# First mixture of experts: router weights of half the units spread by DMA, and second layers two pairs of units behind the first

## The chip, the core and the metric

The kernel runs on one core of a Trainium2 chip. The metric is the device time of one execution in microseconds (us). The kernel before took 1125.37 us, the median of three runs (1125.1 to 1126.29). The changed kernel computes the same outputs. The engines are TensorE (PE, with PEld for its weight loads), VectorE (DVE), ScalarE (ACT), GpSimd (POOL) and SyncE (SP), which here only issues DMAs.

## The reference, cut to what matters

Four sequences of 4128 tokens of 64 features (4096 from an image, 32 from text) pass through a dynamic convolution and a text embedding, an attention, a first mixture of experts, a retention layer and a second mixture. The change lies in the first mixture:

```python
logits = tokens @ router_w.T                      # 8 experts
probs = softmax(logits)
rw, re = top_k(probs, 2)                          # the best two
rw = rw / max(rw.sum(-1), 1e-12)
combine = zeros((N, 8)).at[arange(N), re].set(rw)
out = tokens
for e in range(8):
    h = gelu(tokens @ w1[e] + b1[e])              # 64 -> 64
    y = h @ w2[e] + b2[e]                         # 64 -> 64
    out = out + combine[:, e:e+1] * y
```

The kernel multiplies by `combine` before the second layer: it weighs `h` and sums the experts in PSUM, with the biases brought in by a matmul of `combine` with `b2`.

## The kernel before, in words

The tokens are 33 tiles of 128 positions for each of the four sequences. Three tiles make a group, so a group is 1536 tokens and there are NG = 11 groups. Features lie on partitions during the mixture: 64 partitions hold one sequence, 64 the next, and 384 columns (TW) hold the group's positions.

A group is worked off in U = 8 units. Unit u is chunk c = u // 4 (two of the four sequences) and expert pair e = u % 4. For each unit:

- TensorE runs the first layer (`hidden`, L539): two matmuls into banks 0 to 3 of PSUM, two units in turn.
- ScalarE applies GELU (`act`, L1331) from PSUM to `hact`, which has four buffers.
- TensorE spreads the unit's router weights over 64 partitions each (`spread`, L549): a one-hot matrix `pickM` times the transposed weights `combT`, into banks 4 and 5, which have no second buffer. The next spread waits until the weighing has read them.
- VectorE weighs (`weigh`, L1035): `hc` = `hact` times those banks, into one of four buffers.
- TensorE runs the second layer (`outputs`, L558) and sums it in bank 6. Ahead of the first pair of a chunk stands a matmul for the bias (`start_out`, L511).

When the four pairs of a chunk are in, ScalarE copies bank 6 to `obuf` (`evac_out`, L1306), TensorE transposes it back into bank 7 (`turn_back`, L503), and VectorE adds it to the hidden state (`add_chunk`, L1024). That last operation counts the semaphore `mh_added` up.

Bank 7 also serves the router of the group ahead: two transposes of its tokens (`turn`, L476, copied by ScalarE L1284), its logits (L489), and the transpose of its finished weights (`turn_comb`, L496), which ScalarE copies to `combT` (L1293). Top two and weights are some 20 small VectorE instructions (`top_two`, `weights`, L966 to L1015), strewn between the weighings.

The order is written out by hand, engine by engine, in a `step` of four parts v (TensorE) or k (VectorE, ScalarE) for each group; every engine works its list strictly in order, with semaphore waits between them. On TensorE, part v holds the first layers of units 2v and 2v+1 and the second layers of the pair before, 2v-2 and 2v-1. The step's last instruction on TensorE is `turn_comb` for the group ahead; below, a period is the time from one `turn_comb` to the next. The second mixture (L1076 on, phase "x") already spreads its weights by DMA: ScalarE copies the weights' 32 rows to `cT` (L1298), SyncE stores them to DRAM (L1574) and loads them back 64 times over into `cS` (L1581).

Of the kernel before, what the change touches and what calls it, by code (L numbers as in the profile page):

```python
# [24 lines left out]
P = 128  # L25
# [35 lines left out]
def build(nc, a, out, wd_dram, cb_dram):  # L61
    with ExitStack() as ctx:
# [84 lines left out]
        bias2H = sb("bias2H", [P, 2, P], F32R)  # L147
# [64 lines left out]
        with deep:  # L212
            lg = sb("lg", [P, 12, GT * E], F32, deep)
            rt = sb("rt", [P, 8, GT], F32, deep)
            comb = sb("comb", [P, GT * E], F32, deep)
            ztm = sb("ztm", [P, 2, 2, TW], F32, deep)
            combS = sb("combS", [P, GT, 32], F32R, deep)
            combT = sb("combT", [P, 2, TW], F32R, deep)
            zt = sb("zt", [P, 2, 2, TW], F32, deep)
            cT = sb("cT", [32, 2, TW], F32, deep)  # L220
# [3 lines left out]
            with experts:  # L224
                hact = sb("hact", [P, 4, 2, TW], F32, experts)
                hc = sb("hc", [P, 4, 2, TW], F32, experts)
                obuf = sb("obuf", [P, 2, TW], F32, experts)
# [18 lines left out]
        def gram_pe(pe):  # L246
# [90 lines left out]
            def back(j):  # L337
# [8 lines left out]
                if j == 19:  # L346
                    pe.wait_ge(S("mct_ready"), 1)
# [183 lines left out]
        def mix1_pe(pe):  # L531
# [20 lines left out]
            def outputs(g, par, u):  # L552
# [4 lines left out]
                for h in range(2):  # L557
                    mm = pe.matmul(ps[half[h], 6, 0:TW], fw2[:, e, :], hc[:, u % 4, h, :], start=False, stop=(e == 3), skip_group_check=True)  # L558
# [38 lines left out]
            spread(NG - 1, (NG - 1) % 2, U - 1)  # L597
# [325 lines left out]
        def deep_prep_p(p, link):  # L923
# [7 lines left out]
            spots = ident[:, :].rearrange("p (h c y) -> p h c y", h=2, c=2)  # L931
            for h in range(2):
                ins = p.tensor_tensor(pickH[:, h], spots[:, h, :, 0:E], spots[:, h, :, E:2 * E], ALU.add)
# [11 lines left out]
            link(p.tensor_copy(bias2H[:, :, :], bias2[:, :, :]))  # L945
            link(p.tensor_tensor(bias2S[:, :, :], bias2[:, :, :], bias2H[:, :, :].bitcast(F32), ALU.subtract))
            for r in range(0, P, 32):
                ins = p.tensor_copy(bias2S[r:r + 16, :, :], bias2H[r:r + 16, :, :])
            link(ins)
# [38 lines left out]
        def weights(v, ph, g):  # L988
# [8 lines left out]
            if ph == "x":  # L997
                if late(g, 1):
                    v.wait_ge(S("xct_mm"), g)
                cs = combS[:, :, :].rearrange("p (t q) x -> p t q x", t=TG)  # L1000
                cf = cs[:, :, 0].bitcast(F32)
                c3 = lambda n: lg[:, n, :].rearrange("p (t x) -> p t x", t=TG)
                link(v.tensor_tensor(cf, c3(2), c3(3), ALU.add))
                link(v.tensor_scalar(cs[:, :, 2], cf, 1.0, None, ALU.mult))
                v.tensor_tensor(cs[:, :, 1], cf, cs[:, :, 2].bitcast(F32), ALU.subtract)
                v.tensor_tensor(cs[:, :, 3], cf, cs[:, :, 2].bitcast(F32), ALU.subtract).then_inc(S("xcomb_ready"), 1)
                yield
                return
# [909 lines left out]
```

## Time and profile before

| | |
|---|---|
| median of three runs | 1125.37 us |
| the profiled execution | 1124.79 us, its span 1123.0 us |
| PE busy in the span | 979.7 us, 87% |
| DVE busy | 743.3 us, 66% |
| ACT busy | 440.1 us, 39% |
| POOL busy | 251.3 us, 22% |
| first mixture | from 405.0 to 624.5 us of the span |

The times in the rows are microseconds from the span's start. A bracket at a row's end is the time for which the engine was idle before it and what ended that. An entry with x8 covers several instructions in a row; TensorE's entries overlap slightly, so that the pace is read from one start to the next.

### The profile page before, as it was taken

Reading aid. Unit: us, or ns where it says so; the run is one execution under the profiler, and the core shown is the slowest. Engines: PE = TensorE matmul, PEld = TensorE weight load, DVE = VectorE, ACT = ScalarE, POOL = GpSimd, SP = SyncE. Lnnn points to the kernel's source line nnn. Section 1 sums busy time; section 2 is a strip of 40 time slices with the busy share of each in tenths; the row PEclk is TensorE's granted clock in tenths of the full one; section 3 lists DMA queues with packets and bytes.
Section 4 is the critical chain, followed back from the end, with each engine's and each line's share of the span. In section 5 each row is a group of like instructions: output and inputs, shape, how many; then the busy total and the mean of one; then the engine's idle time right before and its main releaser. Section 6 shows DMA issues by size and latency. Waiting matters only on the chain. (4 is left out here: it accounts for less than half of the span.)

```text
span 1123.0 us, 18062 instructions
## 1 busy us (share of the span) xinstructions
PE 979.7 (87%) x7190; PEld 582.8 (52%) x7190; DVE 743.3 (66%) x1375; ACT 440.1 (39%) x644; POOL 251.3 (22%) x172
## 2 busy tenths in 40 slices
PE   2689976699999988999997799999679999999996
PEld 0234445467776744545453477777534444444442
DVE  1799968744545567676767488888756676666651
ACT  1010035323333344444444123323245656566653
POOL 1000035144344350000001144344222221111100
PEclk9699989899999999999999799999889999999999
DMA  8976020000000000000000000000065555585554
GB/s 184 197 169 138 0 62 27 1 4 1 1 1 1 1 29 1 1 1 1 1 1 1 15 15 29 29 29 15 3 139 128 118 133 123 125 182 127 121 124 96
DMA packets 42178, 66.69 MB, mean 59 GB/s; under 512 B 30800, under 2 KB 32816, under 8 KB 40304
## 3 DMA queue, kind: packets, MB, share of 16 engines
q1 hardware_dynamic: 41600, 64.89, 25.8%
q8 instruction: 58, 0.95, 0.4%
q10 hardware_dynamic: 432, 0.59, 0.2%
q14 instruction: 24, 0.20, 0.1%
q0 software_dynamic: 64, 0.07, 0.0%
HBM read 60.14 MB, written 5.36 MB: 58 GB/s over the span
## 5 line engine op out<-in xcount | busy, mean ns | idle before, releaser
L425 POOL TENSOR_TENSOR ln_rs<-ln_ve,nhalf 128x12 f32<-128x12 f32 x44 | 100.6, 2287 | 317.5 <-DVE ln_ve L382 218.9
L1365 ACT ACTIVATE hc<-ps 128x768 f32<-128x768 f32 x176 | 133.0, 807 | 78.3 <-PE ps L613 78.0
L613 PE MATMUL ps<-zc,gw1x 64*64 64x384 f32 x1408 | 132.9, 493 | 9.2 <-DVE zc L1086 9.2
L624 PE MATMUL ps<-hc,gw 64*64 64x384 f32 x1408 | 129.2, 482 | 0.0
L1086 DVE SCALAR_TENSOR_TENSOR zc<-ztm,cS 128x768 f32<-128x768 f32 x88 | 99.8, 1149 | 41.1 <-DMA cS<-router_weights 37.3
L1035 DVE TENSOR_TENSOR hc<-hact,ps 128x768 f32<-128x768 f32 x88 | 83.8, 953 | 55.3 <-PE ps L549 34.2
L1644 PE MATMUL ps<-ring,ident 128*128 128x512 f32 x224 | 99.1, 603 | 5.5 <-DVE ring L1743 2.5
L888 DVE TENSOR_TENSOR zs<-sig,ps 128x768 f32<-128x768 f32 x44 | 41.9, 954 | 84.7 <-PE ps L323 67.9
L1331 ACT ACTIVATE hact<-ps,fb 128x768 f32<-128x768 f32 x88 | 74.4, 897 | 53.5 <-PE ps L539 53.5
L624 PEld LDWEIGHTS ps<-hc,gw 64*64 64x64 f32 x1408 | 53.8, 133 | 59.7 <-issue 55.6
L613 PEld LDWEIGHTS ps<-zc,gw1x 64*64 64x64 f32 x1408 | 50.1, 134 | 60.8 <-issue 58.9
L450 POOL TENSOR_TENSOR lnbuf<-hid,ln_mean 128x768 f32<-128x768 f32 x21 | 31.6, 1504 | 200.0 <-DVE ln_mean L438 199.8
L1644 PEld LDWEIGHTS ps<-ring,ident 128*128 128x128 f32 x224 | 43.1, 194 | 61.0 <-issue 52.5
L1459 POOL TENSOR_TENSOR rot<-rA,rB 128x512 f32<-128x512 f32 x33 | 48.4, 1467 | 100.7 <-DVE rB L1139 100.7
L323 PE MATMUL ps<-ztH,wmH 128*128 128x384 f32 x176 | 64.7, 368 | 4.0 <-DVE wmL L880 4.0
L558 PE MATMUL ps<-hc,fw 128*64 128x384 f32 x352 | 67.5, 504 | 0.3 <-DVE hc L1035 0.3
L539 PE MATMUL ps<-ztm,fw 64*128 64x384 f32 x352 | 64.0, 483 | 0.7 <-DVEq L920 0.7
L1249 ACT ACTIVATE sig<-ps,bgc 128x768 f32<-128x768 f32 x44 | 39.7, 902 | 60.6 <-PE ps L309 58.3
L1743 DVE TENSOR_TENSOR ring<-rows,wdyn 128x2048 f32<-128x2048 f32 x28 | 62.6, 2283 | 1.2 <-PE ps L1644 1.1
L323 PE MATMUL ps<-ztL,wmH 128*128 128x384 f32 x176 | 60.1, 341 | 0.0
L323 PE MATMUL ps<-ztH,wmL 128*128 128x384 f32 x176 | 59.7, 339 | 0.0
L421 ACT ACTIVATE lnbuf<-lnbuf 128x768 f32<-128x768 f32 x44 | 36.9, 840 | 39.1 <-DVE lnbuf L375 22.2
(238 smaller groups left out, 1696.9 us busy)
## 6 DMA issues: line engine op xcount, KB each, us to landing
cS<-router_weights SPq DMA_DIRECT2D x88, 384.0 KB, 8.7
rows<-in_x_rows_dram SPq DMA_DIRECT2D x24, 528.0 KB, 11.3
tabc<-in_tables_dram SPq DMA_DIRECT2D x11, 384.0 KB, 3.0
out_dram<-hid SPq DMA_DIRECT2D x8, 384.0 KB, 10.5
xch<-in_x_dram SPq DMA_DIRECT2D x2, 1024.0 KB, 10.2
lnbuf<-in_x_dram SPq DMA_DIRECT2D x2, 1024.0 KB, 21.6
wdyn<-dynamic_weights SPq DMA_DIRECT2D x8, 144.0 KB, 3.2
out_dram<-hid SPq DMA_DIRECT2D x4, 256.0 KB, 3.7
```

The costliest lines, as they stand in the source:

```text
L323: mm = pe.matmul(ps[:, 2 + 2 * (k % 2) + h, 0:TW], w[:, 2 * i + h, pair, P * mc:P * mc + P], z[:, g, pair, :], start=(n == 0), stop=(n == 5))
L425: p.tensor_tensor(ln_rs[:, par], ln_ve[:, par], nhalf[:, :], ALU.pow).then_inc(S(ph + "rs_ready"), 1)
L539: mm = pe.matmul(ps[:, 2 * (u % 2) + h, 0:TW], fw1[half[h], P * e:P * e + P], ztm[half[h], par, c, :], start=True, stop=True)
L558: mm = pe.matmul(ps[half[h], 6, 0:TW], fw2[:, e, :], hc[:, u % 4, h, :], start=False, stop=(e == 3), skip_group_check=True)
L613: mm = pe.matmul(ps[half[f], 2 * (u % 2) + h, 0:TW], gw1x[half[h], P * e + 64 * f:P * e + 64 * f + 64], zc[half[h], k, :], start=True, sto ...
L624: mm = pe.matmul(ps[half[h], ZX + r, 0:TW], gw2[half[r], e, :], hc[half[r], u % 4, h, :], start=(e == 0), stop=(e == 7), skip_group_check= ...
L1035: v.tensor_tensor(hc[:, u % 4], hact[:, u % 4], ps[:, 4:6, 0:TW], ALU.mult).then_inc(S("mhc_ready"), 1)
L1086: v.scalar_tensor_tensor(zc[:, k:k + 2, :], ztm[:, par, q // 4, :].unsqueeze(1).to_broadcast([P, 2, TW]), 1.0, cS[:, q // 4, e:e + 2, :], ...
L1331: s.activation(hact[:, u % 4], ps[:, b:b + 2, 0:TW], ACT.Gelu, bias=fb1[:, e:e + 1]).then_inc(S("mh_act"), 1)
L1365: s.activation(hc[:, u % 4], ps[:, b:b + 2, 0:TW], ACT.Relu).then_inc(S("xh_act"), 1)
L1644: mm = pe.matmul(ps[:, base + q, :], ident[:, :], ring[:, k % RING, 8 * q:8 * q + 8, :], start=(n == 0), stop=(n == NTERM - 1))
L1743: return v.tensor_tensor(buf, rows[:, u, i, :, j:j + WW], wdyn[:, u, 3 * i + j, :].unsqueeze(1).to_broadcast([P, CP, WW]), ALU.mult)
```

## The change

1. **Weights by DMA for units 4 to 7.** `spread` on TensorE stays for units 0 to 3 of each group. For units 4 to 7 SyncE stores `cT` to DRAM and loads it into a new tile `cM`, 64 partitions at a time, in two lots (`mcs_in0` for units 4 and 5, `mcs_in1` for 6 and 7) of four DMAs. `weigh` of these units reads `cM` in SBUF and not PSUM. `evac_comb` copies twice, `cT` first and then `combT`, as in the second mixture. The layout of `combS`, `pickM` and the bias matrix `bias2S` changes so that the first 32 rows hold the full weights.
2. **Second layers two pairs behind.** Part v on TensorE now holds the second layers of units 2v-4 and 2v-3. The copy, the transpose back and the addition of each chunk move later with them: chunk 0 of a group is now finished in the next step's first half.
3. **Six buffers for `hc`**, indexed over groups.

```diff
@@ spread (TensorE)
-                    pe.wait_ge(S("mct_ready"), g + 1)
-                if late(g, 1) or u >= 1:
+                    pe.wait_ge(S("mcx_ready"), g + 1)
+                if u >= 1:
                     pe.wait_ge(S("mhc_ready"), U * g + u)
+                elif late(g, 1):
+                    pe.wait_ge(S("mhc_ready"), U * (g - 1) + 4)
...
@@ step (TensorE)
                 for v in range(U // 2):
-                    if v:
+                    if v in (1, 2):
                         spread(g, par, 2 * v - 1)
-                    elif late(g, 1):
-                        spread(g - 1, 1 - par, U - 1)
                     hidden(g, par, 2 * v)
                     hidden(g, par, 2 * v + 1)
-                    spread(g, par, 2 * v)
+                    if v < 2:
+                        spread(g, par, 2 * v)
...
-                    if v == 3:
-                        if late(g, 1):
-                            pe.wait_ge(S("mh_added"), 2 * g)
-                        turn_back(pe, "m", g, 0)
-                    for u in (2 * v - 2, 2 * v - 1):
+                    for u in (2 * v - 4, 2 * v - 3):
...
+                        turn_back(pe, "m", g - 1, 0)
+                    if v == 2 and late(g, 1):
+                        pe.wait_ge(S("mh_added"), 2 * g - 1)
                         turn_back(pe, "m", g - 1, 1)
                     if v == 3 and ahead is not None:
-                        pe.wait_ge(S("mh_added"), 2 * g + 1)
+                        if late(g, 1):
+                            pe.wait_ge(S("mh_added"), 2 * g)
+                        else:
+                            pe.wait_ge(S("mlg_used"), ahead + 1)
                         turn_comb(pe, "m", ahead)
@@ weigh and step (VectorE)
-                v.wait_ge(S("mc_mm"), U * g + u + 1)
-                if late(g, 1) or u >= 4:
-                    v.wait_ge(S("my_mm"), U * g + u - 3)
-                v.tensor_tensor(hc[:, u % 4], hact[:, u % 4], ps[:, 4:6, 0:TW], ALU.mult).then_inc(S("mhc_ready"), 1)
+                if u < 4:
+                    v.wait_ge(S("mc_mm"), 4 * g + u + 1)
+                    spread = ps[:, 4:6, 0:TW]
+                else:
+                    v.wait_ge(S("mcs_in%d" % (u // 2 - 2)), 64 * (g + 1))
+                    spread = cM[:, u - 4]
+                if late(g, 1) or u >= 6:
+                    v.wait_ge(S("my_mm"), U * g + u - 5)
+                v.tensor_tensor(hc[:, (U * g + u) % 6], hact[:, u % 4], spread, ALU.mult).then_inc(S("mhc_ready"), 1)
...
                     if k == 2 and late(g, 1):
-                        add_chunk(v, "m", g - 1, 1)
+                        add_chunk(v, "m", g - 1, 0)
...
-                    if k == 3:
-                        add_chunk(v, "m", g, 0)
+                    if k == 3 and late(g, 1):
+                        add_chunk(v, "m", g - 1, 1)
@@ step (ScalarE)
+                    if k == 0 and late(g, 1):
+                        evac_out(s, "m", U, g - 1, 0)
                     if k == 0 and ahead is not None:
                         evac_z(s, "m", ahead, 1 - par, 0)
-                    if k == 0 and late(g, 1):
-                        evac_out(s, "m", U, g - 1, 1)
...
+                    if k == 1 and late(g, 1):
+                        evac_out(s, "m", U, g - 1, 1)
                     if k == 2:
-                        evac_out(s, "m", U, g, 0)
@@ SyncE
+            def half_spread(g):
+                if g >= 2:
+                    sp.wait_ge(S("mcs_in1"), 64 * (g - 1))
+                sp.wait_ge(S("mct_ready"), g + 1)
+                sp.dma_start(cb_dram[g % 2].rearrange("b (e n) -> (b e) n", e=E), cT[:, g % 2, :]).then_inc(S("mct_put"), 16)
+                sp.wait_ge(S("mct_put"), 16 * (g + 1))
+                src = cb_dram[g % 2].rearrange("(h c) (q i j n) -> c q j i h n", c=2, q=2, i=2, j=2)
+                for q in range(2):
+                    if g == 0:
+                        sp.wait_ge(S("attn_free"), 1)
+                    else:
+                        sp.wait_ge(S("mhc_ready"), 8 * (g - 1) + 6 + 2 * q)
+                    for i in range(2):
+                        for j in range(2):
+                            sp.dma_start(cM[64 * j:64 * j + 64, 2 * q + i], src[1, q, j, i].partition_broadcast(64)).then_inc(S("mcs_in%d" % q), 16)
```

**Where the order moves.** On TensorE, from one transpose of the weights (`combS`) to the middle of the step's first half, before:

```order
L496 MATMUL ps<-ident,combS 128x128 x3
L549 MATMUL ps<-combT,pickM 128x384 x2
L539 MATMUL ps<-ztm,fw 128x384 x4
L549 MATMUL ps<-combT,pickM 128x384 x2
L476 MATMUL ps<-ident,mz 128x128 x3
L558 MATMUL ps<-hc,fw 64x384 x4
```

and at the same place now, with new line numbers (L552 is the spread, L540 the first layer, L512 the bias, L561 the second layer):

```order
L497 MATMUL ps<-ident,combS 128x128 x3
L540 MATMUL ps<-ztm,fw 128x384 x4
L552 MATMUL ps<-combT,pickM 128x384 x2
L477 MATMUL ps<-ident,mz 128x128 x3
L512 MATMUL ps<-combT,bias2S 128x384
L561 MATMUL ps<-hc,fw 64x384 x4
```

The spread of unit 7 is gone, and the bias of chunk 1, which starts a new sum in bank 6, now stands ahead of this first second layer.

On TensorE, the end of the step, from the spread of unit 3 to the next transpose of the weights, before:

```order
L549 MATMUL ps<-combT,pickM 128x384 x2
L539 MATMUL ps<-ztm,fw 128x384 x4
L549 MATMUL ps<-combT,pickM 128x384 x2
L558 MATMUL ps<-hc,fw 64x384 x4
L549 MATMUL ps<-combT,pickM 128x384 x2
L539 MATMUL ps<-ztm,fw 128x384 x4
L549 MATMUL ps<-combT,pickM 128x384 x2
L503 MATMUL ps<-ident,obuf 128x128 x3
L511 MATMUL ps<-combT,bias2S 128x384
L558 MATMUL ps<-hc,fw 64x384 x4
L496 MATMUL ps<-ident,combS 128x128 x3
```

and now:

```order
L552 MATMUL ps<-combT,pickM 128x384 x2
L540 MATMUL ps<-ztm,fw 128x384 x4
L512 MATMUL ps<-combT,bias2S 128x384
L561 MATMUL ps<-hc,fw 64x384 x4
L504 MATMUL ps<-ident,obuf 128x128 x3
L540 MATMUL ps<-ztm,fw 128x384 x4
L561 MATMUL ps<-hc,fw 64x384 x4
L497 MATMUL ps<-ident,combS 128x128 x3
```

Three spreads are gone from here; one bias, one transpose back and two pairs of second layers remain.

On ScalarE, from the copy of the transposed weights to the end of the step's first half, before:

```order
L1293 ACTIVATE combT<-ps 128x384
L1331 ACTIVATE hact<-ps,fb 128x768 x2
L1284 ACTIVATE ztm<-ps 128x384
L1306 ACTIVATE obuf<-ps 128x384
L1284 ACTIVATE ztm<-ps 128x384
```

and now (L1295 and L1296 are the two copies of the weights, L1328 is GELU, L1303 the copy of the sum in bank 6):

```order
L1295 ACTIVATE cT<-ps 32x384
L1296 ACTIVATE combT<-ps 128x384
L1328 ACTIVATE hact<-ps,fb 128x768 x2
L1303 ACTIVATE obuf<-ps 128x384
L1284 ACTIVATE ztm<-ps 128x384 x2
```

One copy is added ahead of the first two GELUs, and the copy to `obuf` (now of chunk 0, before of chunk 1) stands directly behind them.

## Rows read from the trace of the kernel before

**Rows 1.** Busy time by stretch: first step, nine periods, last step.

```profile
405.03:426.38 21.35, 15.52 (x93) 8.06 (x94) 16.87 (x34) 10.36 (x14) 12.58 (x7) 1.00 0.11 38
426.38:598.05 171.67, 162.64 (x982) 84.27 (x982) 116.40 (x270) 83.64 (x126) 0.00 (x0) 1.00 0.00 1
598.05:624.51 26.46, 20.24 (x104) 9.03 (x104) 17.66 (x24) 10.08 (x14) 5.18 (x2) 0.94 0.00 1
```

**Rows 2.** Timeline, PE, DVE and ACT, one period: start, us, engine, line, operation.

```profile
502.69 0.55 PE L496 MATMUL ps<-ident,combS 128*128 128x128 f32 x3 [0.39 <-DVE hid L1024]
...
503.16 0.45 PE L549 MATMUL ps<-combT,pickM 64*128 64x384 f32 x2
...
503.27 0.49 ACT L1293 ACTIVATE combT<-ps 128x384 fp32r<-128x384 f32 x1 [2.23 <-PE ps L496]
503.44 1.45 PE L539 MATMUL ps<-ztm,fw 64*128 64x384 f32 x8
...
504.30 1.69 ACT L1331 ACTIVATE hact<-ps,fb 128x768 f32<-128x768 f32 x2 [0.54 <-PE ps L539]
...
504.81 0.44 PE L549 MATMUL ps<-combT,pickM 64*128 64x384 f32 x2
...
505.17 0.55 PE L476 MATMUL ps<-ident,mz 128*128 128x128 f32 x3
...
505.65 1.51 PE L558 MATMUL ps<-hc,fw 128*64 128x384 f32 x8
505.88 0.49 ACT L1284 ACTIVATE ztm<-ps 128x384 f32<-128x384 f32 x1
...
513.12 0.44 PE L549 MATMUL ps<-combT,pickM 64*128 64x384 f32 x2
...
513.77 0.95 DVE L1035 TENSOR_TENSOR hc<-hact,ps 128x768 f32<-128x768 f32 x1 [1.02 <-PE ps L549]
...
517.27 0.44 PE L549 MATMUL ps<-combT,pickM 64*128 64x384 f32 x2 [0.61 <-DVE hc L1035]
...
520.29 0.94 DVE L1035 TENSOR_TENSOR hc<-hact,ps 128x768 f32<-128x768 f32 x1
...
521.15 0.55 DVE L1024 TENSOR_TENSOR hid<-hid,ps 128x384 f32<-128x384 f32 x1
...
521.75 0.44 PE L496 MATMUL ps<-ident,combS 128*128 128x128 f32 x2 [0.39 <-DVE hid L1024]
```

**Rows 3.** Timeline, second mixture: copies of the weights, store, loads, first users.

```profile
862.65 0.48 ACT L1298 ACTIVATE cT<-ps 32x384 f32<-32x384 f32 x1 [0.99 <-PE ps L496]
...
863.03 0.46 ACT L1299 ACTIVATE combT<-ps 128x384 fp32r<-128x384 f32 x1
863.20 0.31 SPq L1574 DMA_DIRECT2D router_weights<-cT  x1
...
864.74 4.92 SPq L1581 DMA_DIRECT2D cS<-router_weights  x8
...
870.76 0.96 DVE L1086 SCALAR_TENSOR_TENSOR zc<-ztm,cS 128x768 f32<-128x768 f32 x1 [2.05 <-DMA cS<-router_weights]
...
874.32 0.96 DVE L1086 SCALAR_TENSOR_TENSOR zc<-ztm,cS 128x768 f32<-128x768 f32 x1 [0.45 <-DMA cS<-router_weights]
```

**Rows 4.** Line L1086 alone: ns shortest/median/longest, first and last start.

```profile
L1086 DVE SCALAR_TENSOR_TENSOR zc<-ztm,cS x88: 943/957/2226, 819.5 to 1101.4; 128x768 f32<-128x768 f32 x88
```

**Rows 5.** Timeline, first step: DVE and the step's last transpose.

```profile
414.88 0.26 DVE L979 TENSOR_TENSOR lg<-lg,rt 128x96 f32<-128x96 f32 x1
...
415.62 0.95 DVE L1035 TENSOR_TENSOR hc<-hact,ps 128x768 f32<-128x768 f32 x1 [0.48 <-PE ps L549]
...
424.05 0.26 DVE L1009 TENSOR_TENSOR comb<-lg 128x96 f32<-128x96 f32 x1
...
426.38 0.55 PE L496 MATMUL ps<-ident,combS 128*128 128x128 f32 x3 [1.35 <-DVE hid L1024]
```

**Rows 6.** Timeline, the mixture's last addition.

```profile
623.96 0.55 DVE L1024 TENSOR_TENSOR hid<-hid,ps 128x384 f32<-128x384 f32 x1 [2.16 <-PE ps L503]
```

More of the change, by code:

```diff
@@ L218, in build @@
             combT = sb("combT", [P, 2, TW], F32R, deep)
+            cT = sb("cT", [32, 2, TW], F32, deep)
+            spreadS = ExitStack()
+            with spreadS:
+                cM = sb("cM", [P, 4, 2, TW], F32, spreadS)
             zt = sb("zt", [P, 2, 2, TW], F32, deep)
-            cT = sb("cT", [32, 2, TW], F32, deep)
             zc = sb("zc", [P, 6, TW], F32, deep)
@@ L557, in outputs @@
                 for h in range(2):
-                    mm = pe.matmul(ps[half[h], 6, 0:TW], fw2[:, e, :], hc[:, u % 4, h, :], start=False, stop=(e == 3), skip_group_check=True)
+                    mm = pe.matmul(ps[half[h], 6, 0:TW], fw2[:, e, :], hc[:, (U * g + u) % 6, h, :], start=False, stop=(e == 3), skip_group_check=True)
                 mm.then_inc(S("my_mm"), 1)
@@ L596, in mix1_pe @@
             steps(pe, step)
-            spread(NG - 1, (NG - 1) % 2, U - 1)
+            for u in (U - 4, U - 3):
+                outputs(NG - 1, (NG - 1) % 2, u)
+            pe.wait_ge(S("mh_added"), 2 * NG - 2)
+            turn_back(pe, "m", NG - 1, 0)
             for u in (U - 2, U - 1):
@@ L944, in deep_prep_p @@
             p.tensor_tensor(gw1x[:, :], gw1x[:, :], b1row[:, :], ALU.add)
[L945 to L949, printed above, removed]
+            link(p.tensor_copy(bias2S[:, :, :], bias2[:, :, :]))
+            link(p.tensor_tensor(bias2S[0:64, :, :], bias2[0:64, :, :], bias2S[0:64, :, :].bitcast(F32), ALU.subtract))
             link(p.tensor_copy(bias2xS[:, :, :], bias2x[:, :, :]))
@@ L1291, in evac_comb @@
             s.wait_ge(S(ph + "ct_mm"), g + 1)
-            if ph == "m":
-                s.activation(combT[:, par, :], ps[:, 7, 0:TW], ACT.Copy).then_inc(S("mct_ready"), 1)
-            else:
-                if late(g, 2):
-                    s.wait_ge(S("xct_put"), 16 * (g - 1))
-                b = 2 if g == 0 else bank["x"]
-                s.activation(cT[:, par, :], ps[0:32, b, 0:TW], ACT.Copy).then_inc(S("xct_ready"), 1)
-                s.activation(combT[:, par, :], ps[:, b, 0:TW], ACT.Copy).then_inc(S("xcx_ready"), 1)
+            if late(g, 2):
+                s.wait_ge(S(ph + "ct_put"), 16 * (g - 1))
+            b = 2 if ph == "x" and g == 0 else bank[ph]
+            s.activation(cT[:, par, :], ps[0:32, b, 0:TW], ACT.Copy).then_inc(S(ph + "ct_ready"), 1)
+            s.activation(combT[:, par, :], ps[:, b, 0:TW], ACT.Copy).then_inc(S(ph + "cx_ready"), 1)
         def evac_out(s, ph, U, g, c):
@@ L1550, in _ @@
                 for c in range(2):
-                    for i in range(4):
-                        r = 64 * h + 32 * c + E * i
-                        sp.dma_start(bias2[r:r + E, c, D * h:D * h + D], A["L0_ffn_b2"]).then_inc(n, 16)
                     b = 2 * h + c
                     for q in range(0, P, 32):
+                        sp.dma_start(bias2[q + E * b:q + E * b + E, c, D * h:D * h + D], A["L0_ffn_b2"]).then_inc(n, 16)
                         sp.dma_start(bias2x[q + E * b:q + E * b + E, c, D * h:D * h + D], A["L1_ffn_b2"]).then_inc(n, 16)
@@ L1562, in tab_load @@
                              else A["tables"][bass.ds(g, 1)].rearrange("o p t c -> (o p) t c")).then_inc(S("tab_in%d" % par), 16)
-            sp.wait_ge(S("attn_free"), 1)
+            def half_spread(g):
[13 more added lines that the diff above has]
+                            sp.dma_start(cM[64 * j:64 * j + 64, 2 * q + i], src[1, q, j, i].partition_broadcast(64)).then_inc(S("mcs_in%d" % q), 16)
+            half_spread(0)
             tab_load(0, 0)
             tab_load(1, 1)
+            for g in range(1, NG):
+                half_spread(g)
+            sp.wait_ge(S("mcs_in0"), 64 * NG)
+            sp.wait_ge(S("mcs_in1"), 64 * NG)
             for g in range(2, NG):
```

36 lines of the change are left out of this document (13 added, 23 removed).

## The prediction

> **What bounds the kernel now.** I read the table of busy time by stretch first, because shares over the whole span say nothing of this stage. The first mixture has three stretches [rows 1]: a first step of 21.35 us, nine periods from 426.38 to 598.05, and a last step of 26.46 us. A period is 171.67 / 9 = 19.07 us. In the nine periods TensorE is busy for 162.64 of 171.67 us (95%), VectorE for 116.40 (68%), ScalarE for 83.64 (49%), and TensorE's granted clock is 1.00. So TensorE nearly fills the stage, and one is led to price the change by the TensorE work that it removes. The timeline of one period [rows 2] shows what that misses. TensorE's two waits, 0.61 us ahead of the spread of unit 5 and 0.39 us ahead of the transpose of the weights, both end with VectorE. From the weighing of unit 3 (513.77) to the end of the addition (521.15 + 0.55 = 521.70) VectorE runs without a gap that TensorE could shorten: four weighings, the rest of the top two, the weights, the addition. That is 7.93 us in series, and TensorE's next transpose begins 0.05 us behind it (521.75). Each period is therefore a loop of two parts: TensorE from the transpose (502.69) to the spread of unit 3 (513.12), 10.43 us; then VectorE from there to the next transpose (521.75), 8.63 us. Together 19.06. The spreads of units 4, 5 and 6 stand beside VectorE's part, and only that of unit 7 stands in TensorE's.
>
> **What the change does to the loop.** Call the start of the transpose of the weights T.
>
> TensorE's part. The spread of unit 7 goes: 503.16 to 503.44, 0.28 us. Up to the end of the transpose of the tokens ahead TensorE then needs 505.65 - 502.69 - 0.28 = 2.68 us (2.58, if the 0.10 us that spread 0 loses to the weighing of unit 7 goes too; it no longer waits for that). There the order has a new neighbour: the bias of chunk 1, which starts a new sum in bank 6, and must wait until ScalarE has copied chunk 0 out of it. Before, that copy had been made in the step's third part. Now it stands on ScalarE behind the two copies of the weights and the first two GELUs. Its time: the first copy starts at T + 0.58 (503.27 - 502.69), the second 0.38 later (863.03 - 862.65 [rows 3]), T + 0.96. That one lasts 0.46, of which some 0.05 overlap with the next, so ScalarE is free for the GELUs at about T + 1.38. The first layer now starts at T + 0.47, and its GELU could begin 0.86 later (504.30 - 503.44), at T + 1.33. So the GELUs start at about T + 1.4. The next instruction of ScalarE starts 1.58 later (505.88 - 504.30), T + 2.98, lasts 0.49, and with 0.06 for the semaphore TensorE passes at T + 3.53. TensorE would have been there at T + 2.58 to 2.68: **a new wait of about 0.9 us in each period**. Behind it, up to the spread of unit 3, stand the bias, two pairs of second layers, two transposes, the spreads of units 1 and 2, a first layer and the logits. That is the same set that stood between 505.65 and 513.12, 7.47 us. So the spread of unit 3 comes at T + 11.00 and not at T + 10.43: 0.57 us later.
>
> VectorE's part. Its order is the same from the weighing of unit 3 on: the addition in the fourth part is now that of chunk 1 of the group before, at the same place behind the weighing of unit 6, and the transpose of the weights waits for it (`mh_added` 2g). The split of the weights has one small instruction more; the pitch of four short ones in place of three longer ones is about equal, which I set at +0.03. The weighings of units 4 to 6 read SBUF in place of PSUM: 0.95 us from PSUM (513.77 [rows 2]), 0.96 us for the same 768 elements with both inputs in SBUF (870.76 [rows 3], median 957 ns over 88 [rows 4]). So no change. VectorE's part is 8.63 + 0.03 = 8.66.
>
> The new period is 11.00 + 8.66 = 19.66 against 19.06, **+0.60 us, times nine: +5.4 us**. The three spreads that stood beside VectorE's part are worth nothing: TensorE's list there shrinks, and it waits some 2 us for the addition in place of 0.61 + 0.39. The bounds of the 0.60: the pitch behind the second copy is known to 0.1 us and the 0.65 us from spread to weighing (513.77 - 513.12) may be 0.1 less, so +0.45 to +0.75, or +4.0 to +6.8 over nine.
>
> The Trainium skill's page VectorE: DVE Perf Modes, section on the TRN2 errata, gives VectorE 58 cycles beside the elements from SBUF and 120 from PSUM at 0.96 GHz. By it each weighing from SBUF would be an estimated 0.065 us shorter, and the nine periods with three of them each would give back 1.8 of the 5.4 us. The trace has 0.95 and 0.96 us side by side, so it shows no such difference, and I go by the rows.
>
> **The DMAs.** Eight loads of 192 KB for each group. In the second mixture the store is issued 0.07 us behind the first copy (862.65 + 0.48 to 863.20), the loads 1.54 us later (864.74), eight issues take 4.92 us, and the first 768 KB are there 6.0 us after the first issue (870.76), the second 3.6 us later (874.32) [rows 3]. Here: first copy done at T + 1.06, loads issued at T + 2.7, the first lot in at T + 8.7, the second at T + 12.3. The weighing of unit 4 comes behind that of unit 3 (T + 11.65) and an addition of 0.55, so not before T + 13, that of unit 6 at T + 18.2 (513.77 to 520.29 is 6.52). They have over 4 and almost 6 us to spare, hence nothing. The buffers are free in time, since the weighing of unit 5 of the group before ends ahead of T and that of unit 7 just behind it. The price from below is 0; from above, with rows of 1.5 KB at half the pace of those of 6 KB (7.2 us a lot in place of 3.6: in at T + 12.3 and T + 19.5), unit 6 would be 1.3 us late or more, and the store of the next group later with it, +12 to +20 us in all.
>
> **First step.** It has no chunk to add, and the transpose of the weights no longer waits for an addition of its own group. VectorE could begin the weighing of unit 3 when its small operations are done, at 414.88 + 0.29 = 415.17 and not at 415.62, since the spread no longer waits behind a pair of second layers: 0.45 us [rows 5]. The weights would be begun at 424.05 - 0.45 = 423.60 and be split some 0.95 us later, so T is 424.6 against 426.38: -1.8 us. Against it, the weighing of unit 5 now has both inputs in SBUF, while POOL is at work for 12.58 us of this step [rows 1]. Line L1086, of the same kind, once took 2226 ns against its median of 957 [rows 4]. So 0 to 1.3 us are to be added, and I take 0.5: -1.3 us.
> The skill's page SBUF — State Buffer, section Who interferes with whom, says that VectorE with two SBUF inputs and GpSimd reading SBUF exclude each other for a whole instruction. It speaks against this edit, and would put the loss at the upper end; the rows show only that such a stretch occurs.
>
> **Last step.** From 598.05 to 624.51 (623.96 + 0.55 [rows 6]) are 26.46 us. All four spreads leave (1.28 us: 2 x 0.28 and 2 x 0.36 [rows 2]); the wait for the copy of 0.9 us and two more pairs of second layers behind the last first layer come. VectorE is loaded by the next layer's norms in both, 17.66 us busy. Between -1.3 and +0.4; I take -0.6.
>
> **Sum.** -1.3 + 5.4 - 0.6 = +3.5 us on the profiled execution's 1124.79, 1128.3. The median of the runs stands 0.6 above that execution, so 1128.9 us. The copy added once in the attention (0.4 us) I set at nothing: by the page's slices TensorE is busy there for nine tenths and ScalarE for three or four, so at most 0.4 is missed. The forecast's own range is +0.9 (4.0 - 1.8 - 1.3) to +6.9 (6.8 - 0.3 + 0.4), or 1126.3 to 1132.3.
>
> **Rivals.**
> *TensorE is the bound, so its saved work counts.* 95% busy speaks for it. The period would be 19.06 less the waits of 1.0 and the spreads of 1.28: 16.8 us, nine times -2.3, -20 us and about 1103. Against it stands that both waits end with VectorE and that VectorE's part is unbroken. It would need the weighing of unit 3 to come some 3 us earlier. Chance 5%.
> *The copy out of bank 6 comes early enough.* If ScalarE were done with it by T + 2.6, TensorE's part would be 10.1, 0.35 us shorter than before, nine times -0.33, and with the first and last step -5 us: 1120.5, faster. It decides by the queue behind which the copy stands, which the timeline gives as 0.9 us too long. Chance 8%.
> *The DMAs are late.* 192 KB in 1.5 KB rows is a shape that no row shows. +12 to +20 us, 1137 to 1145. It decides from 5.5 us of lateness. Chance 10%.
> *The clock drops.* TensorE would be idle for 3 us of each 19.7, 2 of them in one piece. In the last step, with 20.24 busy of 26.46, the granted clock fell to 0.94 on average; in the first, with 15.52 of 21.35, it stayed at 1.00 [rows 1]. A dip of 3 us at half the rate in each period costs up to 1.5 us, +13 in all, 1142. Chance 7%.
> *The loop as computed*, 70%.
>
> **From these the numbers.** What can be told from no change is 0.2%, 2.25 us. Faster than 1123.1: the first two rivals, 13%. Within 0.2%, up to 1127.6: the lower third of the forecast, 20%. Slower: the rest of the forecast and the last two rivals, 67%. The range of 8 in 10 reaches from 1124.5, below the forecast's own lower end, to 1134.5, a little into the late DMAs.
>
> **What would show it.** In the changed profile the period between two transposes of the weights is 19.5 to 19.8 us. TensorE waits 0.8 to 1.1 us ahead of the bias matmul, ended by ScalarE's copy to `obuf`, and about 2 us ahead of the transpose of the weights, ended by VectorE's addition. The weighings of units 4 to 7 take 0.95 us and never wait for a DMA. TensorE's busy time in the nine periods falls by about 12 us while the stretch grows by 5. It is wrong if the period is under 19.1 us, if `cM` appears among the waits, or if the clock is below 1.00 in the nine periods.

## The result, and the profile after

The changed kernel took 1137.22 us, the median of 4 runs (1136.25 to 1137.95), against 1125.83 (1125.1 to 1126.91) for the kernel before on the same chip: ratio 1.01, 95% interval 1.0082 to 1.0117. It is slower by 11.4 us. The forecast, 1128.9 in a range to 1134.5, had the sign right and a third of the size. The profiled execution took 1137.95 us, its span 1136.1, which is 13.1 more than the span before.

Busy time by stretch, which answers to [rows 1] (the columns are those of that group: PE, PEld, DVE, ACT, POOL busy, then TensorE's granted clock): first step, nine periods, last step, then one period at full clock and the one behind it.

```profile
405.57:425.95 20.38, 12.54 (x75) 6.68 (x76) 16.39 (x34) 9.87 (x13) 13.22 (x7) 1.00 0.43 116
425.95:608.88 182.93, 162.26 (x909) 81.88 (x909) 116.86 (x281) 85.92 (x135) 0.00 (x0) 0.95 0.31 81
608.88:637.26 28.38, 23.50 (x106) 9.83 (x106) 17.98 (x25) 11.27 (x16) 5.18 (x2) 0.82 0.23 57
...
486.78:506.60 19.82, 17.22 (x101) 8.74 (x102) 12.90 (x32) 9.48 (x15) 0.00 (x0) 1.00 0.33 83
506.60:527.19 20.59, 18.64 (x101) 9.33 (x101) 12.89 (x32) 9.59 (x15) 0.00 (x0) 0.92 0.31 79
```

The mixture begins 0.54 us later, the first step is 0.97 shorter, the nine periods 11.26 longer (forecast 5.4), the last step 1.92 longer (forecast 0.6 shorter). That is 12.75 of the 13.1. The nine periods are, in order, 21.19, 19.83, 19.81, 19.82, 20.59, 20.61, 20.73, 19.81 and 20.54 us. So behind the first there are two kinds: at full clock 19.82, and 0.7 to 0.9 more where the clock falls. In the whole stretch it is now 0.95 and was 1.00.

The timeline of the period at full clock, which answers to [rows 2]:

```profile
486.78 0.55 PE L497 MATMUL ps<-ident,combS 128*128 128x128 f32 x3 [1.73 <-DVE hid L1018]
487.25 1.56 PE L540 MATMUL ps<-ztm,fw 64*128 64x384 f32 x8
487.36 0.48 ACT L1295 ACTIVATE cT<-ps 32x384 f32<-32x384 f32 x1 [2.65 <-PE ps L497]
487.75 0.46 ACT L1296 ACTIVATE combT<-ps 128x384 fp32r<-128x384 f32 x1
487.91 0.31 SPq L1565 DMA_DIRECT2D router_weights<-cT  x1
488.22 1.69 ACT L1328 ACTIVATE hact<-ps,fb 128x768 f32<-128x768 f32 x2
488.35 0.64 PE L552 MATMUL ps<-combT,pickM 64*128 64x384 f32 x2
488.92 0.55 PE L477 MATMUL ps<-ident,mz 128*128 128x128 f32 x3
489.46 5.13 SPq L1575 DMA_DIRECT2D cM<-router_weights  x8
489.80 0.49 ACT L1303 ACTIVATE obuf<-ps 128x384 f32<-128x384 f32 x1
490.34 0.44 PE L512 MATMUL ps<-combT,bias2S 128*128 128x384 f32 x1 [0.88 <-ACT obuf L1303]
497.92 0.44 PE L552 MATMUL ps<-combT,pickM 64*128 64x384 f32 x2
498.57 0.95 DVE L1034 TENSOR_TENSOR hc<-hact,ps 128x768 f32<-128x768 f32 x1 [0.75 <-PE ps L552]
505.13 0.95 DVE L1034 TENSOR_TENSOR hc<-hact,cM 128x768 f32<-128x768 f32 x1
506.00 0.55 DVE L1018 TENSOR_TENSOR hid<-hid,ps 128x384 f32<-128x384 f32 x1
506.60 0.55 PE L497 MATMUL ps<-ident,combS 128*128 128x128 f32 x3 [1.73 <-DVE hid L1018]
```

This is the loop of the prediction. TensorE passes the copy to `obuf` at T + 3.56 after a wait of 0.88 us, spreads unit 3 at T + 11.14, and waits 1.73 us for the addition; VectorE's part is 8.68. The period behind the transpose at 506.60 begins like this (TensorE's entries):

```profile
507.08 2.38 PE L540 MATMUL ps<-ztm,fw 64*128 64x384 f32 x8
508.68 1.10 PE L552 MATMUL ps<-combT,pickM 64*128 64x384 f32 x2
509.71 0.90 PE L477 MATMUL ps<-ident,mz 128*128 128x128 f32 x3
510.84 0.55 PE L512 MATMUL ps<-combT,bias2S 128*128 128x384 f32 x1 [0.22 <-ACT obuf L1303]
511.32 1.51 PE L561 MATMUL ps<-hc,fw 128*64 128x384 f32 x8
```

The same four groups take 2.38, 1.10, 0.90 and 0.55 us in place of 1.56, 0.64, 0.55 and 0.44: for 3.4 us, from 507.68 on, the clock stands at the lower of its two levels, 1.2 GHz: a granted clock of 0.50. The bias comes at T + 4.24, not T + 3.56. Of the time lost, 0.66 us fell into the wait for `obuf` (0.88 before, 0.22 now), and 0.8 reached the period. Four of the eight periods behind the first have such a stretch, each with the same idle piece of 1.73 us ahead.

The DMAs, which answer to [rows 3], are as forecast: one store, eight loads issued in 5.13 us, each there 4.5 us (median) after its issue, and no weighing waits for `cM`. The weighings by source, answering to [rows 4] (ns shortest, median and longest):

```profile
L1034 DVE TENSOR_TENSOR hc<-hact,ps x44: 948/954/955, 408.8 to 624.5; 128x768 f32<-128x768 f32 x44
L1034 DVE TENSOR_TENSOR hc<-hact,cM x44: 944/952/967, 418.8 to 631.7; 128x768 f32<-128x768 f32 x44
```

and what ended the idle time of TensorE's matmuls (weight loads not counted) ahead of the bias, and ahead of the transpose of the weights in the nine periods (us in all, times):

```profile
  ACT obuf L1303: 6.8, 11
```

```profile
  DVE hid L1018: 15.5, 9
```

The first step, which answers to [rows 5]:

```profile
415.73 0.95 DVE L1034 TENSOR_TENSOR hc<-hact,ps 128x768 f32<-128x768 f32 x1
...
421.61 0.95 DVE L1034 TENSOR_TENSOR hc<-hact,cM 128x768 f32<-128x768 f32 x1
421.74 2.48 POOL L466 TENSOR_TENSOR hid<-hid,mz 128x768 f32<-128x768 f32 x1
422.48 1.77 DVE L996 TENSOR_SCALAR rt<-rt 128x12 f32<-128x12 f32 x1
...
425.95 0.87 PE L497 MATMUL ps<-ident,combS 128*128 128x128 f32 x3 [5.60 <-DVE combS L1009]
```

and the last, with the addition that answers to [rows 6]:

```profile
608.88 0.55 PE L497 MATMUL ps<-ident,combS 128*128 128x128 f32 x3 [1.72 <-DVE hid L1018]
609.36 2.27 PE L540 MATMUL ps<-ztm,fw 64*128 64x384 f32 x8
...
613.62 2.83 PE L561 MATMUL ps<-hc,fw 128*64 128x384 f32 x8
```

```profile
625.95 0.55 PE L504 MATMUL ps<-ident,obuf 128*128 128x128 f32 x3 [1.95 <-DVE hid L1018]
626.43 2.26 PE L540 MATMUL ps<-ztm,fw 64*128 64x384 f32 x8
...
636.71 0.55 DVE L1018 TENSOR_TENSOR hid<-hid,ps 128x384 f32<-128x384 f32 x1 [2.09 <-PE ps L504]
```

Two stretches at the lower clock lie in it, of 6.8 and 3.4 us by the granted clock, behind idle pieces of 1.72 and 1.95 us.

### The profile page after: what moved, and what is told of

Its sections match the earlier page's. It is cut to its first block and busy times, and to the rows that moved or that the text cites. A ratio compares the mean times of both kernels' runs of the same rounds, so it can differ in the third digit from the quotient of the medians.

```text
span 1136.1 us, 18033 instructions
## 1 busy us (share of the span) xinstructions
PE 980.9 (86%) x7102; PEld 580.5 (51%) x7102; DVE 743.9 (65%) x1386; ACT 443.6 (39%) x655; POOL 250.0 (22%) x168
## 5 line engine op out<-in xcount | busy, mean ns | idle before, releaser
L1086 DVE SCALAR_TENSOR_TENSOR zc<-ztm,cS 128x768 f32<-128x768 f32 x88 | 99.8, 1149 | 42.2 <-DMA cS<-router_weights 39.4
L1328 ACT ACTIVATE hact<-ps,fb 128x768 f32<-128x768 f32 x88 | 75.2, 898 | 25.9 <-PE ps L540 25.7
L1034 DVE TENSOR_TENSOR hc<-hact,ps 128x768 f32<-128x768 f32 x44 | 42.0, 954 | 65.5 <-PE ps L552 37.1
L540 PE MATMUL ps<-ztm,fw 64*128 64x384 f32 x352 | 72.3, 533 | 0.7 <-DVEq L927 0.7
L561 PE MATMUL ps<-hc,fw 128*64 128x384 f32 x352 | 68.8, 513 | 0.0
## 6 DMA issues: line engine op xcount, KB each, us to landing
rows<-in_x_rows_dram SPq DMA_DIRECT2D x24, 528.0 KB, 11.4
```

The lines of the kernel that those rows point to most:

```text
L540: mm = pe.matmul(ps[:, 2 * (u % 2) + h, 0:TW], fw1[half[h], P * e:P * e + P], ztm[half[h], par, c, :], start=True, stop=True)
L561: mm = pe.matmul(ps[half[h], 6, 0:TW], fw2[:, e, :], hc[:, (U * g + u) % 6, h, :], start=False, stop=(e == 3), skip_group_check=True)
L1086: v.scalar_tensor_tensor(zc[:, k:k + 2, :], ztm[:, par, q // 4, :].unsqueeze(1).to_broadcast([P, 2, TW]), 1.0, cS[:, q // 4, e:e + 2, :], ...
L1328: s.activation(hact[:, u % 4], ps[:, b:b + 2, 0:TW], ACT.Gelu, bias=fb1[:, e:e + 1]).then_inc(S("mh_act"), 1)
```

## The experiments

My theory after the result: the loop is as computed, 19.82 us, and on top of it the clock falls in some periods because TensorE now stands still for 1.73 us in one piece. Rivals: the DMAs disturb TensorE; a change of the order alone costs more than computed; the weights by DMA cost something themselves. The kernel before ran beside each: 1125.75 us beside part 1 alone, part 2 alone, copy early and idle matmuls, 1126.36 beside part 1 with the addition early, and 1125.62 beside the other four. "Stretches" are periods with a slow restart (the clock falls soon after the transpose) among the eight behind the first, in the one profiled execution. The first period is left out of that count: in every changed kernel but part 2 alone it begins behind a much longer idle piece (2.85 to 5.60 us) and has a slow stretch, whose length differs (3.4 to 10.2 us) also where the first step is the same. Two executions can differ by some 2 us for that alone.

| kernel | median us | ratio, interval | idle ahead of the transpose | period at full clock | stretches |
|---|---|---|---|---|---|
| before | 1125.83 | | 0.39 | 19.07 | 0 |
| changed | 1137.22 | 1.01 [1.0082, 1.0117] | 1.73 | 19.82 | 4 |
| part 1 alone | 1130.12 | 1.0035 [1.0021, 1.005] | 1.92 | 18.77 | 5 |
| part 2 alone | 1136.8 | 1.0099 [1.0083, 1.0116] | 1.08 | 20.15 | 0 |
| copy early | 1121.69 | 0.9972 [0.9954, 0.999] | 1.73 | 18.68 | 2 |
| idle matmuls | 1132.1 | 1.005 [1.0028, 1.0073] | 0.65 | 19.82 | 0 |
| addition early | 1123.79 | 0.9986 [0.9975, 0.9996] | 0.86 | 18.94 | 0 |
| both early | 1112.18 | 0.9878 [0.9861, 0.9895] | 0.86 | 17.81 | 0 |
| part 1, addition early | 1114.05 | 0.9892 [0.9876, 0.9909] | 1.06 | 17.90 | 0 |
| weights first | 1105.52 | 0.9821 [0.9805, 0.9838] | 0 | 16.94 | 0 |
| no loads | 1139.89 | 1.0121 [1.01, 1.0142] | 1.73 | 19.81 | 5 |

Five medians fell outside the range of my own theory for them: part 1 alone 2 us above it, part 2 alone and no loads 0.8 and 0.9 above, copy early 4.3 below and addition early 0.2 below.

**Part 1 alone, with the six buffers.** The second layers go back to one pair behind, and with them, on all three engines, the copies, transposes back and additions of the chunks.

```diff
-                    for u in (2 * v - 4, 2 * v - 3):
+                    for u in (2 * v - 2, 2 * v - 1):
                         if u >= 0:
                             outputs(g, par, u)
...
-                        add_chunk(v, "m", g - 1, 1)
+                        add_chunk(v, "m", g, 0)
```

> Weights by DMA for units 4 to 7 (and six buffers) alone; second layers one pair behind the first, as before. Theory (a period is a loop: TensorE from one transpose of the weights to the spread of unit 3, then VectorE to the next transpose): TensorE's part is 10.43 less the spread of unit 7 and its 0.1 us of delay, 10.05; VectorE's part 8.66; period 18.7. TensorE is idle for about 2 us in one piece ahead of the transpose, so its clock should drop to half for 3.4 us in about half of the periods, at 0.9 us each. Together 1125 to 1128. Rival (the order of the second layers is harmless, the DMA traffic costs the time): 1134 or more. Rival (TensorE's saved work counts): under 1110.

It took 1130.12 us (1128.51 to 1131.43). The loop came out as forecast, 18.77 us, shorter than before: the weights by DMA are worth 0.3 us a period. But the clock falls in the first period (2.23 us longer than 18.77) and in five of the next eight, each 1.57 us longer, which turns the gain into a loss and puts the time above my 1125 to 1128, which had priced each at 0.9. Two periods of this kernel:

```profile
489.19:509.53 20.34, 18.42 (x102) 9.32 (x102) 12.89 (x32) 9.76 (x15) 0.00 (x0) 0.92 0.32 81
568.98:587.74 18.76, 16.84 (x101) 8.62 (x101) 12.89 (x32) 9.55 (x15) 0.00 (x0) 1.00 0.35 88
```

VectorE's work is equal to 0.01 us, and TensorE's busy time is 1.58 longer for the same matmuls, the whole of the difference. No wait for `obuf` takes a part of it here, which is why it costs twice what it costs in the changed kernel.

**Part 2 alone.** All spreads on TensorE, no DMAs, one copy of the weights on ScalarE.

```diff
-                    if v in (1, 2):
+                    if v:
                         spread(g, par, 2 * v - 1)
...
-                    if v < 2:
-                        spread(g, par, 2 * v)
+                    spread(g, par, 2 * v)
```

> Second layers two pairs behind (and six buffers) alone; all eight spreads on TensorE, no DMA of weights. Theory: the bias of chunk 1 waits for the copy to obuf, T + 3.74 and then 7.58, TensorE's part 11.3, VectorE's 8.63, period 19.95; TensorE's waits ahead of the transpose stay short, so no drop of the clock: 1133 to 1136. Rival (DMA traffic costs the time): 1126. Rival (the clock drops whatever stands there): 1138 or more.

1136.8 us (1135.2 to 1137.35), with periods of 20.15 (0.2 over the forecast) and the clock at 1.00:

```profile
485.33 0.55 PE L497 MATMUL ps<-ident,combS 128*128 128x128 f32 x3 [1.08 <-DVE hid L1018]
...
489.07 0.45 PE L512 MATMUL ps<-combT,bias2S 128*128 128x384 f32 x1 [0.70 <-ACT obuf L1300]
```

So the change is a good part with a costly one: the order alone costs 1.08 us a period, the DMAs alone give 0.30 back, and the changed kernel has about the sum, +0.75. TensorE passes the bias at T + 3.74, where before its second layers began at T + 2.96 [rows 2]. The two idle pieces of 0.70 and 1.08 us bring no stretch.

**The copy out of bank 6 early.** From the changed kernel; ScalarE copies chunk 0 before the copies of the weights, not behind the next GELUs.

```diff
                     if k == 3 and ahead is not None:
+                        evac_out(s, "m", U, g, 0)
                         evac_comb(s, "m", ahead, 1 - par)
```

> The changed kernel with one move on ScalarE: chunk 0 is copied to obuf ahead of the copies of the weights, at the end of its own step. Theory: the wait ahead of the bias goes, TensorE's part 10.15 to 10.25, period 18.85 to 18.95 where the clock is full; the 1.7 us idle ahead of the transpose stay and with them the drops of the clock in about half of the periods: 1126 to 1130. Rival (that wait is beside the path, since TensorE waits again for VectorE later): 1137, no change.

1121.69 us (1119.72 to 1128.42, ten runs), faster than I expected. The wait ahead of the bias is gone and the period is 1.14 shorter, the 0.88 of the wait and 0.26 more that I had not counted. The trace shows where these lie: in the period from 481.91 the bias starts at T + 2.45, 0.31 us behind the start of the three transposes of the tokens (484.36 and 484.05), where in the changed kernel TensorE was through with them only at T + 2.68, before it waited. The idle piece of 1.73 remains, and slow restarts with it (one in the first period, two of the next eight, 1.5 to 1.6 us each).

**The addition early.** From the changed kernel; VectorE adds chunk 1 ahead of the weighing of unit 6.

```diff
+                    if k == 3 and late(g, 1):
+                        add_chunk(v, "m", g - 1, 1)
                     weigh(g, 2 * k)
...
-                    if k == 3 and late(g, 1):
-                        add_chunk(v, "m", g - 1, 1)
```

> The changed kernel with one move on VectorE: the addition of chunk 1 stands ahead of the weighing of unit 6. Theory (the transpose of the weights waits for that addition, so everything that VectorE does ahead of it is on the loop): VectorE's part 8.68 - 0.86 = 7.82, period 18.96, TensorE's idle ahead of the transpose 1.73 - 0.86 = 0.87, and with so short an idle stretch most drops of the clock go: 1124 to 1127. Rival (the drops do not follow the idle time): 1128 or more. Rival (the addition is beside the path): 1137.

1123.79 us (1122.69 to 1125.69, ten runs), period 18.94 for a forecast 18.96. Compare one period at full clock of the kernel with the early copy with one of this one:

```profile
481.91:500.59 18.68, 16.96 (x102) 8.71 (x102) 12.89 (x32) 9.59 (x15) 0.00 (x0) 1.00 0.33 88
```

```profile
484.87:503.82 18.95, 17.22 (x101) 8.73 (x101) 12.89 (x32) 9.48 (x15) 0.00 (x0) 1.00 0.34 87
```

Both leave TensorE idle for 1.72 to 1.73 us of a period, with the same work. There it is one piece, here two of 0.86 and 0.87. There the clock falls in two of eight periods, here in none; two of eight alone would prove little, and the count over all kernels stands in the last section. The first period is no gain here: the clock is low for 10.2 us around its start and it takes 22.58 us, against 21.19 in the changed kernel.

**Idle matmuls.** From the changed kernel; ten matmuls into banks 4 and 5, whose result nobody reads, ahead of the transpose of the weights.

```diff
                     if v == 3 and ahead is not None:
+                        for n in range(10):
+                            pe.matmul(ps[:, 4 + n % 2, 0:TW], pickM[half[n % 2], 0:P], combT[half[n % 2], par, :], start=True, stop=True)
```

> The changed kernel with ten idle matmuls (results never read) in each period ahead of the transpose of the weights, where TensorE is idle for 1.73 us; they take 1.65. Theory (the idle stretch lets the clock fall, and the slow restart lies on the loop): granted clock 1.00 in the nine periods, all of them 19.8 us, the excess of 4.6 us over 9 x 19.82 goes: 1131 to 1134. Rival (the drops come from something else, or cost nothing): 1137 or more, since matmuls were only added.

1132.1 us (1129.12 to 1135.02). In the profile:

```profile
504.48 1.15 PE L594 MATMUL ps<-combT,pickM 64*128 64x384 f32 x10
506.28 0.55 PE L497 MATMUL ps<-ident,combS 128*128 128x128 f32 x3 [0.65 <-DVE hid L1020]
```

The period at full clock is unchanged, all eight are at full clock, and the nine take 179.59 us where the changed kernel took 182.93. More work on TensorE made the kernel 5 us faster, within the 1131 to 1134 expected. This prices the clock's part directly: 3.3 us in the periods and 2.35 in the last step (26.03 against 28.38).

**No loads.** From the changed kernel; `cM` is loaded for the first group only.

```diff
+                            if g == 0:
                                 sp.dma_start(cM[64 * j:64 * j + 64, 2 * q + i], ...)
+                            else:
+                                sp.sem_inc(S("mcs_in%d" % q), 16)
```

> The changed kernel without the loads of the weights behind the first group: cM keeps the first group's weights, so units 4 to 7 of the other groups are weighed with those. The store stays. Theory (the DMA traffic has no part in it): as the changed kernel, 1135 to 1139, period 19.82 with drops of the clock in about half of the periods. Rival (the traffic lowers the clock or slows the engines): 1132 or less, fewer drops.

1139.89 us (1137.62 to 1140.23), the slowest of all. Its nine periods:

```profile
424.52:610.77 186.25, 166.65 (x909) 83.56 (x909) 116.81 (x281) 85.94 (x135) 0.00 (x0) 0.93 0.01 3
```

With a DMA share of 0.01 in place of 0.31 the clock is at 0.93. So the loads aren't what lowers it (the small store still runs). That the kernel is even slower than the changed one comes mostly from its first period, 23.43 us for 21.19, around whose start the clock is low for 10.2 us and not 3.4.

**Both moves.** The two edits above, copy and addition early, together.

> Both moves: the copy of chunk 0 early on ScalarE, the addition of chunk 1 ahead of the weighing of unit 6 on VectorE. Theory: 10.0 for TensorE's part (18.68 - 8.68), 7.82 for VectorE's, period 17.8 with the clock full, TensorE idle for 0.9 in each: 1112 to 1116. Rival (the two waits overlap, so the gains do not add): 1119 or more.

1112.18 us (1111.51 to 1112.45), period 17.81, no stretch in the eight. The kernel with the early copy alone spread over 8.7 us in its runs; this one spreads over 0.9.

**Part 1 alone, with the addition early.** If the idle piece of 1.92 us was what hurt part 1, it must go here.

> Part 1 alone with six buffers (weights of units 4 to 7 by DMA, second layers one pair behind as before), and in addition VectorE makes the addition of chunk 0 ahead of the weighing of unit 6 and not behind it, so that the transpose of the weights is released one weighing (0.95 us) earlier. Part 1 alone took 1130.12 us with periods of 18.77 us, 1.57 more in six of nine, TensorE idle for 1.92 us ahead of the transpose. Theory 1 (the loop ends with VectorE, and the half-rate stretches come with the idle piece of nearly 2 us): the period is 17.8 to 17.95, the idle piece about 1.0, no half-rate stretch in the periods but perhaps one at the start: 1130 - 9 x 0.9 - 6 x 1.57 = 1112, 1110 to 1115. Theory 2 (the stretches come with the share of idle time or with the DMAs, not with the length of one piece): periods of 17.85 but still 1.6 more in most: 1118 to 1123. Theory 3 (the addition waits for TensorE's transpose back at its new place and nothing is gained): 1127 to 1131.

1114.05 us (1113.43 to 1114.88), period 17.90, and the clock at 1.00 from the second period on:

```profile
499.33 0.55 DVE L1012 TENSOR_TENSOR hid<-hid,ps 128x384 f32<-128x384 f32 x1
499.79 0.95 DVE L1028 TENSOR_TENSOR hc<-hact,cM 128x768 f32<-128x768 f32 x1
499.93 0.55 PE L497 MATMUL ps<-ident,combS 128*128 128x128 f32 x3 [1.06 <-DVE hid L1012]
```

Moving one weighing behind the addition saved 0.87 us in each of nine periods (7.8) and five stretches of 1.57 (7.9). That makes 15.7; the nine periods are 15.2 shorter (179.00 to 163.83), because the first, still slow at 20.63, gained only 0.37. The medians are 16.1 apart.

**Weights first.** The early copy, and on VectorE the rest of top two ahead of the weighing of unit 4, the weights and the addition ahead of those of units 5 and 6.

```diff
-                    if k:
+                    if k and (k < 3 or ahead is None):
                         weigh(g, 2 * k - 1)
...
+                    if k == 3 and late(g, 1):
+                        add_chunk(v, "m", g - 1, 1)
+                    if k == 3 and ahead is not None:
+                        weigh(g, 5)
                     weigh(g, 2 * k)
```

> The early copy on ScalarE, and on VectorE all of the top two ahead of the weighing of unit 4, the weights and the addition ahead of those of units 5 and 6. Theory: VectorE's part 8.68 - 2 x 0.86 = 6.96, the loop 17.0, about what TensorE has to do by itself in a period (16.8 to 16.9), so TensorE becomes the bound, without idle time for the clock to fall: period 17.0, 1104 to 1109. Rival (some other chain, the weighings that now come late or the GELUs behind them, takes over): period 17.8 or more, 1112 or more.

1105.52 us (1102.38 to 1105.76). It beats both kernels, the one before by 1.8%. In the profile the transpose follows with no wait:

```profile
508.65 1.51 PE L561 MATMUL ps<-hc,fw 128*64 128x384 f32 x8
...
509.56 0.55 DVE L1018 TENSOR_TENSOR hid<-hid,ps 128x384 f32<-128x384 f32 x1
510.02 0.95 DVE L1034 TENSOR_TENSOR hc<-hact,cM 128x768 f32<-128x768 f32 x1
510.16 0.55 PE L497 MATMUL ps<-ident,combS 128*128 128x128 f32 x3
```

The period of 16.94 us is TensorE's own work: the 162.64 / 9 = 18.07 us of before [rows 1] less the 1.28 of the spreads are 16.8. Here the removed work is worth its full time. With all spreads TensorE's own 18.07 us would have been the least a period can take, so no new order alone could have come to this. What the early moves would bring to the kernel before, without part 1, no run shows.

## Why the prediction was right and wrong, point by point

- **TensorE's part of the loop: right.** Wait of 0.88 us (forecast 0.9) ahead of the bias, ended by the copy to `obuf`; spread of unit 3 at T + 11.14 (11.00). From the bias to that spread 7.58 us pass, not 7.47: the set is the same, the order isn't, and the logits take 1.44 us to the next start ahead of a second layer (494.56 to 496.00) where they took 1.36 ahead of the bias (509.49 to 510.85), which is 0.08 of the 0.11. The early copy shows that the wait lies on the loop: without it the period falls by 1.14.
- **VectorE's part: right.** 8.68 us (8.66). The weighings from SBUF take 952 ns and those from PSUM 954. The 58 and 120 cycles of the Trainium skill's page VectorE: DVE Perf Modes (section on the TRN2 errata) would make an estimated 65 ns between them; the trace shows 2 ns.
- **The period at full clock:** 19.82 for 19.66, so +0.75 and not +0.60, the upper bound given; the 0.11 above is most of the miss. Over nine it is +6.75 for +5.4. The direction was not luck: with idle matmuls, at full clock in all periods but the first, the kernel is still slower than before (ratio 1.005, interval 1.0028 to 1.0073).
- **TensorE's busy time: wrong.** It was to fall by about 12 us in the nine periods and went from 162.64 to 162.26, because slow matmuls count as busy. Even at full clock a period has 17.22, 0.85 less than before and not 1.28. In part 1 alone it is 16.84, so the new order itself costs TensorE 0.38 us a period, the 0.11 and the 0.26 of above.
- **The DMAs: right,** no wait.
- **The clock: the step that failed.** The sum has nothing for it, and its forecast sign of being wrong came: 0.95 in the nine periods. I gave it 7% as a rival to the computed loop, because the first step "stayed at 1.00" with 15.52 us busy of 21.35 [rows 1]. That was an argument from the busy share of one stretch. The pieces of idle time would have been the rows to read: 0.61 us at most in a period before [rows 2], and some 2 us in one piece forecast for every period. But the trace before would have settled nothing by itself, for its single pieces speak both ways:

```profile
409.48 0.55 PE L476 MATMUL ps<-ident,mz 128*128 128x128 f32 x3 [2.24 <-ACT ztm L1284]
...
616.31 0.69 PE L549 MATMUL ps<-combT,pickM 64*128 64x384 f32 x2 [2.57 <-DVE hc L1035]
```

  Behind the first, in the first step, the clock stayed at 1.00; with the second, in the last step, it fell to 0.50 for 3.4 us. By what the runs showed, such a term belonged in the sum, with a chance near one half for each period. The rival's price was off too: I had put 1.5 us on top of the loop in each of nine periods (+13, 1142) and treated it as shut out by the loop. It came on top of the loop, in five periods: +4.5 us, 4 times some 0.8 and 1.37 in the first, behind a gap of 5.60 (about 0.3 of that is not the clock: the first period of part 2 alone, at 1.00, is 20.43 for its 20.15). The idle matmuls give 3.3 us of the 4.5 back; the rest is mostly the first period, where they don't help (21.04).
- **The last step: the second miss.** +1.92 for -0.6. Its clock is 0.82 and was 0.94 [rows 1]. With the idle matmuls it takes 26.03, which is -0.43 to before, close to the forecast. So this too is almost all the clock.
- **The first step:** -0.97 for -1.3. The weighing of unit 3 began 0.43 us earlier, counted from the step's start (10.16 for 10.59), as forecast. It was lost again where the weighing of unit 5, now from `cM`, ran beside GpSimd's addition: that took 2.48 us where it had taken 1.83, and L996 behind it 1.77 for 1.12. I had set 0.5 for this; it was 0.65. Part 2 alone, whose weighings all read PSUM, is the test: there the two take 1.82 and 1.12 and the first step is 19.72 us, 0.66 shorter than in the changed kernel. The Trainium skill's page SBUF — State Buffer, section Who interferes with whom, has VectorE and GpSimd share one pair of ports under an exclusive lock. The trace agrees: the two instructions overlap for 0.8 us, and GpSimd's is 0.65 longer than when the weighing read PSUM. The 0.2 us that still miss to -1.3 stand in part 2 alone as well (-1.63 for the -1.8 of the sum before that term); I did not trace them.

## What to carry to other kernels

When work leaves an engine that isn't the end of the loop, its idle time can be collected in one place; forecast how long that piece becomes, not only that it costs nothing. On TensorE compare it with the idle pieces of the periods as they are, and where it is clearly longer, put a slow restart in some share of the periods into the sum, on top of the loop and less whatever wait stands behind it. One long piece that passed at full clock is no proof, since here half of the long ones did. The cure is to look for what the next step waits for: one independent instruction moved behind the awaited one was worth 16 us here, and the removal of TensorE's work paid in full only once its waits were gone.

## What the runs showed of the hardware

- **The clock can fall behind a short idle piece of a busy engine.** With pieces of 1.72 to 1.93 us ahead of the transpose, 16 of the 32 periods counted in the table (changed, part 1 alone, copy early, no loads) begin with a stretch of some 3.4 us at 1.2 GHz, though TensorE is busy for 85% or more of each. In the six kernels with pieces of 0.39 to 1.08 us it is 0 of 48, and 0 of 8 in the one with none. The fall comes 0.6 to 1.5 us after TensorE has started again, so it is the matmuls behind the gap that are slow. The same idle sum in two pieces brought none. Which of the periods are hit isn't settled: neighbours alike in the profile differ, and the runs of one kernel do (1119.72 to 1128.42 us with the early copy). Nor does the length of the piece alone decide: the piece of 2.24 us in the first step passed at 1.00 in all eleven kernels. Between 1.08 and 1.72 us there are only single pieces; the one of 1.35 us ahead of the first transpose before [rows 5] brought no fall. The Trainium skill's page TensorE: Matmul & The Clock Gate, section A second HAM failure mode: psum-queue depth-cycling, tells of an engine that idles briefly between groups and whose clock swings between its two levels; the trace agrees, with 0.92 in such a period and 1.00 in the next.
- **The price depends on what is behind.** The same slow stretch costs 1.6 us where TensorE has no wait behind it to absorb a part (1.57 in part 1 alone, 1.62 with the early copy), and 0.8 where a wait of 0.88 us follows.
- **VectorE and GpSimd disturb each other by where the operands lie.** The same GpSimd addition (once in each first step) took 1.83 us beside a weighing from PSUM and 2.48 beside one with both inputs in SBUF, with the weighings themselves at 954 and 952 ns.
